# Gates projected once per head, 260-byte runs in the decay loads, and 71 expert tiles in a gated-attention and mixture-of-experts kernel

**Trace summary.** How to read it: one execution, slowest core, us unless ns; L and a number is a source line. 1 busy time by engine, 2 the same in 40 slices (tenths; PEclk the granted TensorE clock), 3 DMA queues, 4 the chain that set the end, 5 groups by cost and what they waited for, 6 DMA issues and landing times.

```text
span 860.5 us, 24375 instructions
## 1 busy us (share of the span) xinstructions
PE 775.2 (90%) x8205; PEld 548.8 (64%) x8205; DVE 558.6 (65%) x1195; ACT 423.0 (49%) x811; POOL 409.5 (48%) x436
## 2 busy tenths in 40 slices
PE   5689988898999983899999999999999999998782
PEld 5567767687787763466666666666666666664441
DVE  5799989897988992699433433433343334378785
ACT  4456556564766542343444444444444444445452
POOL 4133436776777776781899970000000000358773
PEclk9899999998999996899999999999999999999996
DMA  7423333343454337881111112111111212336564
GB/s 245 112 71 88 114 89 112 113 123 104 127 153 127 118 120 264 281 292 42 47 60 56 64 56 63 56 63 57 56 62 58 61 57 62 91 105 207 181 195 134
DMA packets 71382, 96.56 MB, mean 112 GB/s; under 512 B 8800, under 2 KB 58080, under 8 KB 71264
## 3 DMA queue, kind: packets, MB, share of 16 engines
q1 hardware_dynamic: 58560, 68.78, 27.2%
q0 software_dynamic: 6528, 17.83, 6.2%
q10 hardware_dynamic: 6176, 8.40, 3.0%
HBM read 63.25 MB, written 31.72 MB: 110 GB/s over the span
## 4 chain that ended last, share of the span: by engine, by line
PE 46%; POOL 9%; issue 5%; DVE 2%; DMA 1%; ACT 1%; POOLq 0%; ACTq 0%; DVEq 0%
PE bank L1230 26%; PE bank L1240 13%; POOL ya L1494 6%; PE bank L1221 4%; PE bank L1215 2%; POOL rsc L1500 1%; DMA ya<-ys_scratch,pos_all 0%; POOL xs_scratch L561 0%; PE bank L754 0%; ACT lnc L1312 0%; DMA ys_scratch<-yo 0%; DVE sdec L896 0%; DVE gg L1447 0%; POOL rs L542 0%; POOL x L580 0%
## 5 line engine op out<-in xcount | busy, mean ns | idle before, releaser
L1230 PE MATMUL bank<-W,xh 128*128 (+1 forms) x832 | 249.0, 381 | 11.5 <-DVE xl L1436 11.0
L1494 POOL DMA_INDIRECT ya<-ys_scratch,pos_all x64 | 63.9, 998 | 249.9 <-DMA ys_scratch<-yo 232.4
L1429 DVE TENSOR_TENSOR gl<-bank,gh 128x512 f16<-128x512 f32 x104 | 71.8, 690 | 162.9 <-ACT gh L1280 162.9
L1230 PE MATMUL bank<-W,xl 128*128 (+1 forms) x416 | 158.2, 380 | 0.0
L1240 PE MATMUL bank<-W,gh 128*128 (+1 forms) x832 | 143.5, 275 | 0.0
L1230 PEld LDWEIGHTS bank<-W,xh 128*128 128x128 f16 x832 | 80.3, 98 | 69.5 <-DVE xl L1436 15.9
L1240 PE MATMUL bank<-W,gl 128*128 (+1 forms) x416 | 114.1, 274 | 0.0
L1447 DVE SCALAR_TENSOR_TENSOR gg<-sl,w_scale,bank 128x512 f32<-128x512 f32 x104 | 77.7, 747 | 55.1 <-PE bank L1230 51.1
L561 POOL DMA_INDIRECT xs_scratch<-xn,posi x64 | 94.4, 1475 | 31.5 <-issue 19.0
L1240 PEld LDWEIGHTS bank<-W,gh 128*128 128x128 f16 x832 | 81.9, 98 | 31.7
L1304 ACT ACTIVATE yo<-bank,w_scale 128x256 f32<-128x256 f32 x72 | 34.1, 473 | 125.7 <-PE bank L1240 125.7
(11 more groups left out here) (176 smaller groups left out, 1276.6 us busy)
## 6 DMA issues: line engine op xcount, KB each, us to landing
W<-gate_scratch SPq DMA_DIRECT2D x64, 256.0 KB, 5.0
xt<-xs_scratch SPq DMA_DIRECT2D x104, 128.0 KB
ys_scratch<-yo SPq DMA_DIRECT2D x72, 128.0 KB, 1.7
W<-in_L_ffn_ew_dram ACTq DMA_DIRECT2D x15, 512.0 KB, 6.1
W<-in_L_ffn_ew_dram SPq DMA_DIRECT2D x9, 512.0 KB, 8.1
x_in<-in_L_attn_x_dram SPq DMA_DIRECT2D x16, 256.0 KB, 4.2
x_scratch<-x SPq DMA_DIRECT2D x16, 256.0 KB, 2.2
xs_scratch<-xn SPq DMA_DIRECT2D x16, 256.0 KB, 3.1
```

Source lines behind the costliest of these rows:

```text
L1230: last = mm(dst[t.side][:, :], a[t.side][:, k, :], W16[:, e, m, s, k * H:(k + 1) * H], start=(n == 0), stop=(n == 3 * KC - 1))
L1429: V.tensor_tensor(gl[u.side][:, :, :].rearrange("p c t -> p (c t)"), pGT[:, :], gh[u.side][:, :, :].rearrange("p c t -> p (c t)"), ALU.sub ...
L1494: pool.indirect_dma_start(ya[c.side][b][k][:, :], None, ys_d[:, :], bass.IndirectOffsetOnAxis(ap=pos_all[:, c.index, n:n + 1], axis=0)).th ...
```

**Old kernel.**

- time, median of 3: 868.5 us
- profiled execution, its span: 862.63 us, 860.5 us
- busy: PE, PEld, DVE: 775.2, 548.8, 558.6 us
- busy: ACT, POOL: 423.0, 409.5 us
- granted clock, mean: 0.968
- decay scans L855: 32 of 2280 ns, idle 11.4 us before them, on the load of the gates
- gate loads `W<-gate_scratch`: 64 of 256 KB, 5.0 us to landing

**Task.**

```python
# x: (2, 2048, 256); 16 heads of 16; 8 experts, top 2, hidden 512, and one shared expert
def attention(x, Wq, Wk, Wv, Wo, Wg, bg):
    q = elu(x @ Wq.T * SCALE) + 1; k = elu(x @ Wk.T) + 1; v = x @ Wv.T     # per head
    gate = sigmoid(x @ Wg.T + bg)                  # one number per token and head
    for t in range(2048):                          # S: 16 x 16 per batch and head
        S = gate[t] * S + outer(k[t], v[t])
        y[t] = q[t] @ S
    return y @ Wo.T
def ffn(x):                                        # swiglu experts
    return sum(w[e] * swiglu(x, e) for e in top2(x @ gate_w)) + swiglu(x, shared)
x = x + layernorm(attention(layernorm(x)))
x = x + layernorm(ffn(layernorm(x)))
```

**Modification.** The weights of the gates are no longer copied 16 times: TensorE projects 32 rows per batch (each head's gates twice), ScalarE takes one tanh and VectorE one operation over 64 partitions, and one store writes them. In the scratch a head's gates stand by batch, group and chunk, with a leading zero before each chunk of 64, so chunks have 65 numbers (`TZ`), and a chunk's decay load reads 16 runs of 65 numbers for each partition instead of one run of 1024. A fifth load (`gch`), behind those four, brings the 16-fold copy for `totals`. In VectorE's body `gates` moves ahead of the first `weigh`, and `totals` to the end; in GpSimd's body `gated_q` moves to the next body's start. GpSimd's scatter has one `settle` instead of four. The number of routed tiles, (8192 + 8 x 127) // 128, is 71 instead of 72.

```diff
+    TZ = TS + 1
+    GP = 32
-    RT = TOPK * TOK // P + E
+    RT = (TOPK * TOK + E * (P - 1)) // P
...
-        gates_d = nc.dram_tensor("gate_scratch", [2, NU, GH, A * TS], F32).ap()
+        gates_d = nc.dram_tensor("gate_scratch", [2, 2 * GH, A, NU * TZ], F32).ap()
...
             def store_gates(s):
-                need(sp, S["gz_ready"], 2 * (s + 1))
+                need(sp, S["gz_ready"], s + 1)
+                need_dma(sp, gch_loaded, s - 2)
...
-                sp.dma_start(gates_d[s % 2].rearrange("u h n -> h u n"),
-                             gz[0:P:DH, :, :].rearrange("p (u a) t -> p u (a t)", u=NU)).then_inc(g_stored[s % 2], 16)
+                sp.dma_start(gates_d[s % 2].rearrange("h a n -> a h n"), free2(gz[:, :, :])).then_inc(g_stored[s % 2], 16)
...
                     for u in range(NU):
-                        sp.dma_start(gbc[s % 2][u * TS:(u + 1) * TS, w, :],
-                                     gates_d[s % 2, u, w * 4:(w + 1) * 4].rearrange("h n -> (h n)").unsqueeze(0)
-                                     .broadcast_to([TS, 4 * A * TS])).then_inc(g_loaded[s % 2][w], 16)
+                        sp.dma_start(gbc[s % 2][u * TS:(u + 1) * TS, w, :].rearrange("p (n t) -> p n t", t=TZ),
+                                     gates_d[s % 2, w * 4:(w + 1) * 4, :, u * TZ:(u + 1) * TZ]
+                                     .rearrange("h a t -> (h a) t").unsqueeze(0).broadcast_to([TS, 4 * A, TZ])).then_inc(g_loaded[s % 2][w], 16)
+
+                need(sp, S["gam_ready"], s - 1)
+                sp.dma_start(gch[s % 2][:, :], gates_d[s % 2, 0:GH].rearrange("h a n -> h (a n)").unsqueeze(1)
+                             .broadcast_to([GH, DH, A * NU * TZ])).then_inc(gch_loaded[s % 2], 16)
...
             def gate(s):
                 need(act, S["g_done"], s + 1)
-                need(act, S["gz_ready"], 2 * s)
-                for g in range(GR):
-                    act.activation(eg[:, :, :].rearrange("p (u b g) t -> p g b u t", u=NU, b=B)[:, g],
-                                   X2[:, g * B * P:(g + 1) * B * P].rearrange("p (b u t) -> p b u t", b=B, u=NU),
-                                   ACT.Tanh, bias=hbg[:, g:g + 1], scale=0.5).then_inc(S["eg_ready"], 1)
+                need(act, S["gz_ready"], s)
+                act.activation(free2(eg[:, :, :]), X2[0:B * GP, 0:P], ACT.Tanh, bias=hbg[:, :], scale=0.5)\
+                   .then_inc(S["eg_ready"], 1)
...
             for i in range(FIRST, LAST):
+                on(gated_q, i - 2)
                 on(rstd_x, i)
                 on(rstd_x1, i - 3)
                 on(scatter, i - XB)
                 on(rstd_o, i - 2)
-                on(gated_q, i - 1)
                 on(residual, i - 2)
...
             def project_g(s):
                 need(pe, S["kT_ready"], s)
-                project(s, 4, X2, "g_done")
+                need(pe, S["xnT_ready"], s + 1)
+                for k in range(KC):
+                    for b in range(B):
+                        last = mm(X2[b * GP:(b + 1) * GP, 0:P], wg[:, k, :], xnT[s % 2][:, k, b * P:(b + 1) * P],
+                                  start=(k == 0), stop=(k == KC - 1))
+                last.then_inc(S["g_done"], 1)
...
             def gates(s):
-                need(dve, S["eg_ready"], GR * (s + 1))
+                need(dve, S["eg_ready"], s + 1)
                 need_dma(dve, g_stored, s - 1)
-                need(dve, S["gam_ready"], s)
-                V.tensor_scalar(gz[:, :, 1:TS], eg[:, :, 1:TS], 0.5, 0.5, ALU.mult, ALU.add).then_inc(S["gz_ready"], 1)
-                V.tensor_scalar(g0[:, :, 0:1], eg[:, :, 0:1], 0.5, 0.5, ALU.mult, ALU.add).then_inc(S["gz_ready"], 1)
+                V.tensor_scalar(gz[:, :, 1:TZ], eg[:, :, :], 0.5, 0.5, ALU.mult, ALU.add).then_inc(S["gz_ready"], 1)
 
             def totals(s):
-                need(dve, S["gz_ready"], 2 * (s + 1))
+                need_dma(dve, gch_loaded, s)
                 need(dve, S["qg_ready"], NU * (s - 1))
                 need(dve, S["state_ready"], NU * (s - 1))
-                V.tensor_tensor_scan(gam[s % 2], free2(gz[:, :, :]), free2(g0[:, :, :]), 0.0, ALU.mult, ALU.add)\
+                V.tensor_tensor_scan(free3(gam[s % 2]), gch[s % 2][:, :], free2(first[:, :, :]), 0.0, ALU.mult, ALU.add)\
                  .then_inc(S["gam_ready"], 1)
...
                 on(top, i - 4)
+                on(gates, i - 1)
                 on(lambda s: weigh(s, 0), i - 2)
                 on(masked_update, i - 2)
-                on(gates, i - 1)
                 on(advance, i - 2)
...
                 on_batch(place_rows, i - 4)
-                on(totals, i - 1)
                 on(k_feature, i - 1)
...
                 on(scan, i - 1)
                 on(stat_o, i - 2)
                 on(keep, i - 1)
+                on(totals, i - 1)
```

More of the change, by code:

```diff
@@ L88, in sandwich_kernel @@
     T0 = EARLY + RT
-    assert (B, GR, KC, TOPK) == (2, 2, 2, 2) and C % 2 == 0 and HC * D == MW and RT % 2 == 0
+    assert (B, GR, KC, TOPK) == (2, 2, 2, 2) and 2 * HEADS == GP and C % 2 == 0 and HC * D == MW
     assert C * B <= 256
@@ L161, in sandwich_kernel @@
         vpu = [in_late(NU * B * HEADS * VW).rearrange("p (u b h w) -> p u b h w", u=NU, b=B, h=HEADS) for n in range(2)]
-        gam = [in_late(N) for n in range(2)]
+        gam = [in_late(NU * A * TZ).rearrange("p (a u t) -> p a u t", a=A, t=TZ) for n in range(2)]
         qg = [in_late(N).rearrange("p (u b g t) -> p u b g t", u=NU, b=B, g=GR) for n in range(2)]
@@ L166, in sandwich_kernel @@
         um = in_late(NU * A * 32)
-        gbc = [in_late(2 * 4 * A * TS).rearrange("p (w n) -> p w n", w=2) for n in range(2)]
-        dec = in_late(2 * 4 * A * TS).rearrange("p (w n) -> p w n", w=2)
-        wT = sa("wT", [P, 5, KC, D])
+        gbc = [in_late(2 * 4 * A * TZ).rearrange("p (w n) -> p w n", w=2) for n in range(2)]
+        dec = in_late(2 * 4 * A * TZ).rearrange("p (w n) -> p w n", w=2)
+        wT = sa("wT", [P, 4, KC, D])
+        wg = sa("wg", [P, KC, GP])
         gw = sa("gw", [P, KC, E])
-        hbg = sa("hbg", [P, GR])
-        diag = sa("diag", [P, GH * GR, TS])
+        hbg = sa("hbg", [B * GP, 1])
+        diag = sa("diag", [P, 4 * A, TZ])
+        first = sa("first", [P, A * NU, TZ])
         later = sa("later", [P, P], BF16)
@@ L194, in sandwich_kernel @@
         kT = [sa(f"kT{n}", [P, GR, B, P]) for n in range(2)]
-        eg = sa("eg", [P, A * NU, TS])
-        gz = sa("gz", [P, A * NU, TS])
-        g0 = sa("g0", [P, A * NU, TS])
+        eg = sa("eg", [B * GP, NU, TS])
+        gz = sa("gz", [B * GP, NU, TZ])
+        gch = [sa(f"gch{n}", [P, NU * A * TZ]) for n in range(2)]
         state = sa("state", [P, 4, A, 32])
@@ L231, in sandwich_kernel @@
         CONSTANTS = 16
-        VINIT = 12
+        VINIT = 13
         w_loaded = [sem(f"w{n}_loaded") for n in range(5)]
@@ L240, in sandwich_kernel @@
         g_stored = [sem(f"g_stored{n}") for n in range(2)]
+        gch_loaded = [sem(f"gch_loaded{n}") for n in range(2)]
         g_loaded = [[sem(f"g_loaded{n}_{w}") for w in range(2)] for n in range(2)]
@@ L317, in load_weight @@
             if n == 4:
-                for g in range(GR):
-                    eng.dma_start(wraw[:, 4, g, :], Wg[g * GH:(g + 1) * GH, :].unsqueeze(1).broadcast_to([GH, DH, D]))\
-                       .then_inc(w_loaded[4], 16)
+                for n in range(A):
+                    g = n // 2
+                    eng.dma_start(wraw[n * GH:(n + 1) * GH, 4, 0, :], Wg[g * GH:(g + 1) * GH, :]).then_inc(w_loaded[4], 16)
                 return
@@ L357, in sync_a @@
                 load_weight(sp, n)
-            for g in range(GR):
-                sp.dma_start(hbg[:, g:g + 1], bg[g * GH:(g + 1) * GH].unsqueeze(1).unsqueeze(2)
-                             .broadcast_to([GH, DH, 1])).then_inc(hbg_loaded, 16)
+            for n in range(2 * A):
+                g = n // 2 % GR
+                sp.dma_start(hbg[n * GH:(n + 1) * GH, :], bg[g * GH:(g + 1) * GH].unsqueeze(1)).then_inc(hbg_loaded, 16)
             for i in range(FIRST, LAST):
@@ L389, in turn_weights @@
                     act.wait_ge(S["wT_done"], j + 1)
-                    act.activation(free2(wT[:, n]), bank[n][:, :], ACT.Copy, scale=SCALE if n == 0 else 1.0)\
-                       .then_inc(S["wT_ready"], 1)
+                    turned = free2(wg[:, :, :]) if n == 4 else free2(wT[:, n])
+                    act.activation(turned, bank[n][:, 0:KC * GP if n == 4 else KC * D], ACT.Copy,
+                                   scale=SCALE if n == 0 else 1.0).then_inc(S["wT_ready"], 1)
             def normalise(dst, src, rs, sh, ready):
@@ L511, in pool_a @@
             for u in range(NU):
-                link(pool.affine_select(out=diag[:, :, :], in_=diag[:, :, :], compare_op=ALU.not_equal, fill=1.0,
-                                        base=-u * TS, pattern=[[0, GH * GR], [-1, TS]], channel_multiplier=1))
```

(38 more changed lines are left out.)

**Predicted.** It took the attention loop of gates, store, decay loads and scans as the bound: 19.2 us a body instead of 18.0, +18 us over 15 bodies, less 4.5 us for a tile, +13 us: 880 us, range 848 to 905.

**Outcome.** Slower: a run takes 2.3% more time than it did.

| | before | changed |
|---|---|---|
| time, median of 10 | 864.0 us | 884.7 us |
| ratio, with 95% interval | | 1.0226 (1.0189 to 1.0264) |
| profiled execution, its span | 862.63, 860.5 us | 884.62, 882.9 us |
| busy: PE, DVE, ACT, POOL | 775.2, 558.6, 423.0, 409.5 us | 768.7, 554.3, 414.4, 408.3 us |
| granted clock, mean | 0.968 | 0.950 |

The account below looks back on a forecast made before the run.

Parts of the forecast that it names:

- Slower by 13 us, 880 us: Whole kernel: +18 us over 15 bodies, less 4.5 us for the tile; 880 us, chance of slower 0.54.
- VectorE sets the pace, with one idle gap, ahead of the decay scans: Attention stage: VectorE's 18.0 us body is nearly all work, except one wait for the gates' loads before the two scans.
- A 260 B packet was put at 28 ns, and 3.2 us more for a body's loads: Decay loads: 256 packets per DMA engine and body instead of 16, 7.2 us instead of about 4.0 us.
- The loop was put at 19.2 us a body: VectorE's loop: second loads land 12.4 us after the gates' start; second scan 2.2 us, rest 3.4 us, moved scan 1.2 us.
- 18.0 us before: Attention stage before the change: one body of VectorE's loop, 229.05 to 247.03, taken as the period.
- The cumulative scan is paid behind the loads: VectorE's body: the scan leaves the stretch before the decay scans and adds 1.2 us behind them.
- The moved product of q was given no cost: GpSimd's body: the prediction has no term for moving this product to the next body's start.
- If small packets cost nothing more, 843 to 850 us: Decay loads, the strongest opposing case: packets at 16 ns, period 16.6 us; chance given for any faster outcome 0.36.
- One tile less, 4.5 us: Expert stage: one tile less saves 30 matmuls at 332 in 50 us, 4.5 us.
- Some 0.8 us less VectorE work a body: VectorE's body in the attention stage: no less work except some 0.8 us of gates, now one operation on 64 partitions.

**Why the prediction was right, and which steps missed.**

The main cause: in the attention stage VectorE and the DMA transfers form a loop (gates, store, decay loads, decay scans, next gates), and the change makes its loads slow by cutting each partition's 4096 B into 16 runs of 260 B. A second cause hides behind it, the two moves: the cumulative scan of the gates goes to the end of VectorE's body, behind the decay scans, and GpSimd's product of q goes behind its residual add, at the start of its next body. With the runs joined and the moves undone the changed kernel took 853.3 us, 0.987 of before. With only the moves undone it took 884.4 us, 1.023 of before, just as the changed kernel itself (884.7 us, 1.0226), so the short runs are worth 31 us there. With only the runs joined it took 1.010, so the moves are worth 20 us once the loads are quick. In the kernel before, the moves by themselves cost 22 us (1.0255) and short runs of 256 B nothing (1.000).

- **Slower by 13 us, 880 us: right in direction, low in size.** Measured were 884.7 us, 20.7 us more than the median before (864.0 us). In the profiled executions the decay scans' stretch grew by 20.9 us (18 us forecast), the experts' shrank by 4.0 us (4.5 us forecast), and 5.5 us around the decay scans were in no term of the sum.
- **"VectorE sets the pace, with one idle gap, ahead of the decay scans": true of the body that was read, not of the stage.** From 60 to 312 us before, VectorE waited 9.7 us for the loads of the gates and 12.0 us for TensorE's output projection. The second wait had no place in the sum.
- **A 260 B packet was put at 28 ns, and 3.2 us more for a body's loads.** The trace has 28.6 ns, and from the first to the last packet of a step's loads 8.0 us against 5.3 us. It was an estimate between 16 and 35 ns that came out close; nothing in the kernel before could show it. The Trainium skill, page "DMA: Bandwidth & Descriptors", section "How a descriptor splits into AXI transactions", splits an aligned descriptor, by the vendor's account, into transactions of 256 B and a leftover one. 28.6 ns for 260 B against 21.3 ns for 256 B, in different kernels, agree with a cost of the leftover. By the same section a descriptor off a 256 B boundary starts with a transaction from the boundary below, and the bytes fetched ahead of its start still cost; with 256 B runs standing 260 B apart a packet took 21.7 ns, so hardly any such cost showed here. What makes the 260 B packet dearer stays open.
- **The loop was put at 19.2 us a body (one turn of the loop).** One body took 20.07 us: the second scan began 13.3 us after the gates, not 12.4 us. Store to first load was 2.19 us, not 1.82 us, and the load part 10.85 us, not 10.1 us. The step is right and these terms were sized small. Issuing the four loads was no term of the sum; its median is 4.1 us, against 2.4 us before.
- **"18.0 us before" was one body, not the mean.** From first to last decay scan the 15 intervals took 19.1 us each before and 20.5 us after. The growth, 1.4 us, is near the 1.2 us forecast, as both figures were low.
- **The cumulative scan is paid behind the loads: right, but not at its full price.** With the two moves put alone into the kernel before, VectorE's idle time before the decay scans rose from 11.4 to 29.7 us with loads no slower, and the kernel took 1.0255 of before; with the product's move alone these were 6.4 us and 1.0131. The difference, 1.2% or 11 us, goes to the scan's move, less than 15 bodies of 1.2 us. In the changed kernel undoing both moves brought nothing, as the loads were then the limit and the copy of the gates was sent ahead of them.
- **The moved product of q was given no cost: that step failed.** Put alone into the kernel before, it cost 1.3% (11 us). Up to the last decay scan VectorE's wait for TensorE's output projection rose from 12.0 to 20.8 us, and VectorE's own work from 226.0 to 233.6 us, as the updates of the state ran beside GpSimd's operations.
- **"If small packets cost nothing more, 843 to 850 us" failed, as the moves cost too.** With one run for each partition and all else as changed, the kernel took 871.1 us, still 1.0% slower than before. The wait for the loads was nearly back to what it had been (12.2 us), but VectorE waited 18.5 us for TensorE. TensorE had stood idle for 2.05 and 2.66 us in one body and then ran at a granted clock of 0.50, the lower of its two levels (1.2 of 2.4 GHz), where the projection of v took 3.56 us; in a body of the kernel before it took 1.99 us. Only with the moves undone as well did it come to 853.3 us.
- **One tile less, 4.5 us: right.** From the first expert matmul to the end 508.8 us against 512.8 us; with the tile count alone changed the ratio was 0.995 (0.989 to 1.001).
- **Some 0.8 us less VectorE work a body: about right for the gates, but most of it went elsewhere.** From 60 us to the last decay scan the gates' operations fell from 12.4 to 3.8 us in 13 bodies, 0.66 us each. The decay scans, 1040 columns wide instead of 1024, took 2.0 us more and the updates of the state 2.5 us more, and in all VectorE was busy 223.2 us instead of 226.0 us. The time lay in waits: 43.2 us for loads, TensorE and issue against 21.7 us.

Why short packets alone did nothing to the kernel before (1.000 with 256 B runs) is explained in part: packets of 21.3 instead of 28.6 ns make 1.9 us less a body (256 for each DMA engine), and of the 7.1 us that VectorE waited longer for the loads, 4.5 us came back from a shorter wait for TensorE.

**What to carry to other kernels.**

Find the closed loop that sets the body (here gates, store, loads, scans) and charge each change to its place on that loop: work that fills a wait is free, and the same work moved behind the wait is paid, as the cumulative scan of 1.2 us was (11 us over 15 bodies). A load cut into short runs is priced by packets, but undo it together with the moves that came with it before judging either, since here each hid the other's cost: undone alone they brought 11 us and nothing, together 31 us. An operation moved on an engine that looks idle can still cost 1%.

**What the runs showed of the hardware that was not expected.**

- A packet of 260 B took a mean of 28.6 ns and one of 256 B 21.3 ns, in different kernels; 256 B runs at a pitch of 260 B took 21.7 ns.
- SyncE's median for issuing the four decay loads was 4.1 us with 260 B runs and 2.4 us with one run for each partition (1 MB in both); with 256 B runs in the kernel before it was 3.7 us.
- TensorE's granted clock was lower in the stage with more idle gaps of TensorE: its mean was 0.97 before (60 to 312 us, busy 233.6 us) and 0.93 after (60 to 335 us, busy 228.2 us). The median matmul of the projection of v took 379 ns before and 598 ns after.
- A VectorE operation of 128x128 took 0.29 us alone and 1.24 us while GpSimd added two 128x512 tiles; it ended at 224.02 us, 0.15 us after GpSimd's addition.
- TensorE's waits with no releaser in the profile, at the 128 small matmuls that multiply the decayed scores with v, rose from 9.6 us before to 20.1 us after. What it waits for there stays open.
